# Graph layer with routed experts on one core: the closing stage handled in pieces of 256 rows

**Profile.** The page is one execution under the profiler, slowest core; times in us unless marked ns, Lnnn a source line. Parts: engine busy times, 40 slices in busy tenths (PEclk is TensorE's granted clock), DMA queues, the critical chain, the costliest instruction groups (busy, mean ns, idle before and its releaser), DMA issues.

```text
span 2982.2 us, 36431 instructions
## 1 busy us (share of the span) xinstructions
PE 2626.2 (88%) x11779; PEld 2195.2 (74%) x11779; DVE 2519.0 (84%) x2741; ACT 1659.4 (56%) x1809; POOL 204.7 (7%) x194
## 2 busy tenths in 40 slices
PE   5999999999999999999999999999999994443332
PEld 3888888888888888888888888888888883443332
DVE  7798989898989898989898989898989875876675
ACT  2455554645464555454645464546464544886665
POOL 2101010000000000000000000000001000000000
PEclk9999999999999999999999999999999997766666
DMA  8454545454545464545454545454545316999997
GB/s 184 113 170 113 169 108 170 109 156 120 153 127 155 120 161 120 155 120 146 134 134 141 133 148 133 141 126 142 133 148 126 128 71 245 378 414 413 412 413 313
DMA packets 274140, 528.96 MB, mean 177 GB/s; under 512 B 18946, under 2 KB 83522, under 8 KB 274114
## 3 DMA queue, kind: packets, MB, share of 16 engines
q1 hardware_dynamic: 190834, 328.35, 34.5%
q0 software_dynamic: 33024, 68.17, 12.9%
q10 hardware_dynamic: 50256, 132.13, 11.5%
HBM read 398.56 MB, written 130.02 MB: 177 GB/s over the span
## 4 chain that ended last, share of the span: by engine, by line
PE 81%; issue 14%; DMA 2%; POOL 1%; DVE 1%; ACT 0%; SPq 0%; POOLq 0%; DVEq 0%
PE acc L370 81%; DMA out<-in_x 1%; POOL ln_scale L352 1%; DMA l<-in_x 1%; SPq L207 0%; POOL var L348 0%; ACT out L563 0%; DVE ln_stats L856 0%; ACT x_u L570 0%; DVE x_last L853 0%; ACT out L495 0%; DVE bn_scratch L827 0%; DVE zT L688 0%; POOL out L318 0%; DVE bn_scratch L813 0%
## 5 line engine op out<-in xcount | busy, mean ns | idle before, releaser
L370 PE MATMUL acc<-t_hi,s_hi 128*128 128x512 f32 x3584 | 1397.8, 390 | 37.8 <-DVE t_lo L665 26.0
L370 PE MATMUL acc<-t_lo,s_hi 128*128 128x512 f32 x3584 | 1397.0, 390 | 0.0
L370 PE MATMUL acc<-t_hi,s_lo 128*128 128x512 f32 x3584 | 1396.5, 390 | 0.0
L370 PEld LDWEIGHTS acc<-t_hi,s_hi 128*128 128x128 f32 x3584 | 674.2, 188 | 179.3 <-issue 25.4
L370 PEld LDWEIGHTS acc<-t_hi,s_lo 128*128 128x128 f32 x3584 | 674.4, 188 | 140.6
L370 PEld LDWEIGHTS acc<-t_lo,s_hi 128*128 128x128 f32 x3584 | 674.4, 188 | 140.1
L662 DVE TENSOR_TENSOR s_lo<-l,s_hi 128x1024 fp32r<-128x1024 f32 x384 | 468.1, 1219 | 254.8 <-ACT s_hi L458 253.8
L458 ACT ACTIVATE s_hi<-l 128x1024 fp32r<-128x1024 f32 x384 | 404.6, 1054 | 337.3 <-PE acc L370 326.4
L417 PE MATMUL acc<-ident,out_u 128*128 128x128 f32 x960 | 169.9, 360 | 266.1 <-ACT out_u L563 266.1
L417 PEld LDWEIGHTS acc<-ident,out_u 128*128 128x128 f32 x960 | 163.0, 195 | 273.2 <-issue 273.2
L477 ACT ACTIVATE t_hi<-zT 128x1024 fp32r<-128x1024 f32 x192 | 201.4, 1049 | 121.2 <-DVE zT L625 121.2
(11 more groups left out here) (86 smaller groups left out, 1719.4 us busy)
## 6 DMA issues: line engine op xcount, KB each, us to landing
out<-in_x POOLq DMA_DIRECT2D x128, 512.0 KB, 5.6
l<-in_L_gnn_expert_w SPq DMA_DIRECT2D x64, 1024.0 KB, 5.5
l<-in_x SPq DMA_DIRECT2D x63, 1024.0 KB, 6.1
adj_raw<-in_adj SPq DMA_DIRECT2D x484, 128.0 KB, 4.1
outT_scratch<-out ACTq DMA_DIRECT2D x60, 1024.0 KB, 5.4
out_u<-outT_scratch SPq DMA_DIRECT2D x30, 2048.0 KB, 25.1
x_u<-in_x SPq DMA_DIRECT2D x30, 2048.0 KB, 31.2
out_y<-x_u ACTq DMA_DIRECT2D x30, 2048.0 KB, 14.1
```

Of the source, the lines that this page charges most:

```text
L370: last = pe.matmul(acc[bank_set][:, i, :], st[q][:, t, rows], mv[q][:, t, :], start=(first and t == 0 and n == 0), stop=(close and t == 1 ...
```

**Timings so far.**

- time, median of 3: 2981.66 us (2980.22 to 2982.64)
- profiled execution: 2983.94 us, span 2982.2 us
- TensorE busy: 2626.2 us, 88%
- VectorE busy: 2519.0 us, 84%
- ScalarE busy: 1659.4 us, 56%
- last product ends: 2480.64 us after the span's start
- HBM: 398.56 MB read, 130.02 MB written

**Task.**

```python
scores = x.mean(axis=1) @ router_w + router_b
top1 = jnp.argmax(scores, axis=-1)
support = jnp.einsum('bnh,bhk->bnk', x, expert_w[top1])
out = jnp.einsum('bnm,bmk->bnk', adj, support)
s  = segment_sum(out.sum(axis=1), top1, num_segments=4)
ss = segment_sum((out * out).sum(axis=1), top1, num_segments=4)
mean = s / cnt;  var = ss / cnt - mean * mean      # cnt = rows of that expert
y = (out - mean[top1]) * rsqrt(var[top1] + 1e-5) * gamma[top1] + beta[top1]
z = x + relu(y)
return (z - z.mean(-1)) / sqrt(z.var(-1) + 1e-5)
```

**Modification.** The closing stage works in pieces. Each slot's product and x lie in two separate pieces of 1 MB, with a semaphore for each; statistics, power, normalisation and stores go by 256 rows, and GpSimd makes the LayerNorm shift too. The slots have other places in SBUF: the first two are filled in four parts during the last product, as the blocks of its operands come free, and of the next two the product parts are asked for one step before the end and x at the end, as before. The last two slots take the places of the last graph's own product and x. The batch norm totals of the first 15 graphs are taken during the last product. Behind it only the last graph's own moments are added; the factors of its expert come first and release its ReLU, which starts with 256 rows, and those of all graphs are made after the first 256 rows have their statistics. The squares of the last graph's product are summed by quarters, the last quarter on VectorE. Longer removed stretches are cut in the diff to their first line, since the listing above has them.

```diff
-    x_units = x.rearrange("b (j t p) h -> (b j) p t h", j=2, p=P)
-    y_units = y.rearrange("b (j t p) h -> (b j) p t h", j=2, p=P)
+    x_pairs = x.rearrange("b (j t p) h -> (b j) p t h", t=2, p=P)
+    y_pairs = y.rearrange("b (j t p) h -> (b j) p t h", t=2, p=P)
...
-        SLOT_AT = (LSRC, ZT, SR, TR, ADJ, OUT)
-        SLOTS = len(SLOT_AT)
-        out_u = [place(f"out_u{s}", [P, C, HALF], o) for s, o in enumerate(SLOT_AT)]
-        x_u = [place(f"x_u{s}", [P, TILES, H], o + 16 * KB) for s, o in enumerate(SLOT_AT)]
-        x_last = [place(f"x_last{j}", [P, TILES, H], ADJ + j * 16 * KB) for j in range(2)]
+        def quarter(tile, i, j, u=None):
+            chunks = slice(i * HC, (i + 1) * HC) if u is None else slice(i * HC + 2 * u, i * HC + 2 * u + 2)
+            return tile[:, chunks, j * HALF:(j + 1) * HALF]
+        def part(tile, u):
+            return tile[:, 2 * u:2 * u + 2, :]
+        SLOTS = 6
+        out_pieces = [(quarter(zT, 0, 1), quarter(zT, 0, 0)), (quarter(zT, 1, 0), quarter(zT, 1, 1))]
+        out_pieces += [[place(f"out_piece{o}_{i}", [P, HC, HALF], o + i * 8 * KB)[:] for i in range(2)]
+                       for o in (SR, TR)]
+        out_pieces += [(quarter(out, 0, j), quarter(out, 1, j)) for j in range(2)]
+        X_AT = ((LSRC, LSRC + 16 * KB), (LSRC + 24 * KB, LSRC + 8 * KB), (SR + 16 * KB, SR + 24 * KB),
+                (TR + 16 * KB, TR + 24 * KB), (ADJ, ADJ + 8 * KB), (ADJ + 16 * KB, ADJ + 24 * KB))
+        x_pieces = [[place(f"x_piece{s}_{h}", [P, 2, H], o) for h, o in enumerate(pair)] for s, pair in enumerate(X_AT)]
+        bn_scratch = place("bn_scratch", [P, BANK], RAW)
+        last_junk = [place(f"last_junk{c}", [P, HALF], RAW + 2 * KB + c * KB, BF16) for c in range(HC)]
...
+            if isinstance(b, int) and b == B - 1:
+                return last_sums[:, 0, c, k:k + 1]
...
-        x_in = [sem(f"x_in{s}") for s in range(SLOTS)]
-        x_last_in = [sem(f"x_last_in{j}") for j in range(2)]
-        y_last_stored = [sem(f"y_last_stored{j}") for j in range(2)]
-        y_stored = [sem(f"y_stored{s}") for s in range(SLOTS)]
-        relu_done, tile_turned, tile_added, ln_taken, ln_aggregated, ln_var, ln_inverse, ln_ready, y_ready = (
+        x_in, y_stored = ([[sem(f"{n}{s}_{h}") for h in range(2)] for s in range(SLOTS)] for n in ("x_in", "y_stored"))
...
+                def load_out(graph, j, s, i):
+                    sp.dma_start(out_pieces[s][i], outT_blocks[graph, i, j]).then_inc(out_in[s], 16)
+                def load_rows(pair, s, h):
+                    sp.dma_start(x_pieces[s][h][:], x_pairs[pair]).then_inc(x_in[s][h], 16)
                 sp.wait_ge(lo_ready, splits_after(last, 6, 1))
                 for j in range(2):
-                    sp.dma_start(x_last[j][:], x_units[2 * last + j]).then_inc(x_last_in[j], 16)
-                def load_out(graph, j, s):
-                    sp.dma_start(out_u[s][:], outT_units[graph, j]).then_inc(out_in[s], 16)
-                def load_rows(unit, s):
-                    sp.dma_start(x_u[s][:], x_units[unit]).then_inc(x_in[s], 16)
+                    for h in range(2):
+                        load_rows(4 * last + 2 * j + h, 4 + j, h)
                 for n in range(4):
                     sp.wait_ge(out_stored[n], 16 * B)
-                sp.wait_ge(lo_ready, splits_after(last, ALL - 1, 1))
-                for s in (0, 1):
-                    load_out(s // 2, s % 2, s)
-                    load_rows(s, s)
+                for s, h, step in ((0, 0, 3), (0, 1, 4), (1, 0, 5), (1, 1, 6)):
+                    sp.wait_ge(lo_ready, splits_after(last, STEPS + step, 1))
+                    load_out(0, s, s, h)
+                    load_rows(2 * s + h, s, h)
                 sp.wait_ge(pairs_done, pairs_after(last, ALL - 2, 1))
                 for s in (2, 3):
-                    load_out(s // 2, s % 2, s)
+                    for i in range(2):
+                        load_out(1, s % 2, s, i)
                 sp.wait_ge(pairs_done, pairs_after(last, ALL - 1, 1))
                 for s in (2, 3):
-                    load_rows(s, s)
...
+                    for h in range(2):
+                        load_rows(2 * s + h, s, h)
+                for s in (4, 5):
+                    sp.wait_ge(tile_turned, (s - 3) * TILES)
+                    for i in range(2):
+                        load_out(2, s % 2, s, i)
+                    for h in range(2):
+                        sp.wait_ge(y_stored[s][h], 16)
+                        load_rows(2 * s + h, s, h)
+                with sp.Fori(0, CYCLES - 1) as i:
                     for s in range(SLOTS):
                         sp.wait_ge(tile_turned, i * (SLOTS * TILES) + (2 + s + 1) * TILES)
-                        load_out(i * 3 + (3 + s // 2), s % 2, s)
-                        sp.wait_ge(y_stored[s], i * 16 + 16)
-                        load_rows(i * SLOTS + (SLOTS + s), s)
+                        for n in range(2):
+                            load_out(i * 3 + (3 + s // 2), s % 2, s, n)
+                        for h in range(2):
+                            sp.wait_ge(y_stored[s][h], i * 16 + (32 if s > 3 else 16))
+                            load_rows(i * (2 * SLOTS) + (2 * SLOTS + 2 * s + h), s, h)
...
-                for n in range(len(PARTS)):
...
+                pool.wait_ge(bn_var, 1)
+                pool.tensor_tensor(of_last[:, 1], of_last[:, 1], minus_half[:, 0], ALU.pow).then_inc(bn_inverse, 1)
+                pool.wait_ge(bn_var, 2)
+                pool.tensor_tensor(var, var, minus_half[:], ALU.pow).then_inc(bn_inverse, 1)
+                def scale_and_shift(n, s, h):
+                    two = slice(2 * h, 2 * h + 2)
+                    pool.wait_ge(ln_var, n * 2 + (h + 1))
+                    pool.tensor_tensor(ln_scale[s][:, two], ln_var_eps[s][:, two], minus_half[:, 0, 0:2],
+                                       ALU.pow).then_inc(ln_scaled, 1)
+                    pool.wait_ge(ln_scaled, n * 2 + (h + 1))
+                    pool.tensor_tensor(ln_shift[s][:, two], ln_minus_mean[s][:, two], ln_scale[s][:, two],
+                                       ALU.mult).then_inc(ln_ready, 1)
+                for n in range(2):
+                    for h in range(2):
+                        scale_and_shift(n, 4 + n, h)
+                with pool.Fori(0, CYCLES) as i:
                     for s in range(SLOTS):
-                        inverse(i * SLOTS + (2 + s), s)
+                        for h in range(2):
+                            scale_and_shift(i * SLOTS + (2 + s), s, h)
...
-                def turn_unit(unit, rows_of):
-                    pe.wait_ge(relu_done, unit + 1)
+                def turn_unit(n, s):
+                    by_rows = isinstance(n, int) and n == 0
                     for t in range(TILES):
-                        pe.wait_ge(tile_added, unit * TILES + (t + 1))
+                        pe.wait_ge(tile_added, n * TILES + (t + 1))
                         for c in range(C):
-                            last = pe.transpose(tile_ps[t][:, c * P:(c + 1) * P], rows_of(c, t), ident[:])
+                            if by_rows and t % 2 == 0 and c == 0:
+                                pe.wait_ge(relu_done, t // 2 + 1)
+                            if not by_rows and t == 0 and c % HC == 0:
+                                pe.wait_ge(relu_done, n * 2 + (c // HC + 1))
+                            last = pe.transpose(tile_ps[t][:, c * P:(c + 1) * P],
+                                                out_pieces[s][c // HC][:, c % HC, t * P:(t + 1) * P], ident[:])
                         last.then_inc(tile_turned, 1)
-                for j in range(2):
-                    turn_unit(j, lambda c, t: out[:, c, j * HALF + t * P:j * HALF + (t + 1) * P])
-                with pe.Fori(0, UNITS // SLOTS) as i:
+                for n in range(2):
+                    turn_unit(n, 4 + n)
+                with pe.Fori(0, CYCLES) as i:
                     for s in range(SLOTS):
-                        turn_unit(i * SLOTS + (2 + s), lambda c, t: out_u[s][:, c, t * P:(t + 1) * P])
+                        turn_unit(i * SLOTS + (2 + s), s)
...
                         for c in range(HC):
                             last = act.activation(out[:, c, HALF:N], acc[(run + s) % 2][:, c, :], ACT.Copy,
                                                   accum_out=sums_of(b, c, 1))
+                            if isinstance(b, int) and c < HC - 1:
+                                last.then_inc(last_copied, 1)
                         last.then_inc(act_evac, 1)
                         return
                     act.activation(quarter(dest, i2, j2), acc[(run + s) % 2][:], ACT.Copy).then_inc(act_evac, 1)
@@ -504,6 +549,13 @@
                     act.sem_inc(carried, 1)
                     c = (n + HC) % C
                     act.activation(junk[:], out[:, c, :], ACT.Square, accum_out=sums_of(b, c, 2)).then_inc(squared, 1)
```

(216 more changed lines are left out.)

80 lines of the change are left out of this document (4 added, 76 removed).

**Forecast.** The prediction took the kernel behind the last product to be bound by DMA, with only idle queue time to win. An earlier first store (25 us) plus a shorter end (8) less extra work (1) gave 32 us, so 2949 us, range 2941 to 2961.

**After the run.** New time over old: 0.9900, so faster.

The changed kernel takes 2951.78 us (median of 4 runs, 2950.44 to 2952.6) against 2981.56 us before: a ratio of 0.9900, 95% interval 0.9883 to 0.9917, 29.8 us faster. The profiled execution has a span of 2950.0 us (2982.2 before).

What follows compares the result with a forecast made beforehand.

Steps and rivals of the forecast that it cites:

- The kernel is bound by DMA behind the product, and only its idle time counts: Behind the last product: queues move 414 GB/s at full share, so engine savings gain nothing; only idle queue time counts.
- The first store comes 25 us earlier: Behind the last product: the first store at about 2506 us instead of about 2531, 25 us earlier.
- 15 us forecast: Behind the last product: the first ReLU starts at about 2491 us instead of 2505.6, 15 us earlier.
- Filling two slots during the product saves nothing by itself: During the last product: filling two slots then only has them in by its end; no saving by itself.
- The bytes left at the first store are the same, so the time follows that store: Closing stage: six slots stay six, so bytes left at the first store are unchanged and its moment sets the time.
- At the end 8 us are saved, since the last normalisation and store are halved: Kernel end: last normalisation and store are half as long and overlap the other half's statistics, about 8 us less.
- Extra work in the last product costs 0 to 2 us: During the last product: extra DVE and ScalarE work should fit, costing 0 to 2 us.
- The rival, that twice as many transfers of half the size pull the rate down to 380 GB/s: After the first store: 176 MB at 380 instead of 414 GB/s, 38 us longer, about 2988 us; chance of slower 0.015.
- The sum: Whole kernel: 25 us in front plus 8 at the end less 1 of cost, 32 us, so 2949 us.

**Why the time fell by 30 us, and what the prediction had right and wrong.**

The main cause: in the closing stage, where outputs are normalised and stored in units of 512 rows, the DMA runs at its full rate of 414 GB/s nearly all the time, and the change shortens the stretch behind the last product in which it does not. Let the loss of a stretch be its length times (1 - rate / 414). From the evacuation (the last product is taken out of PSUM) to the end, the kernel before moved 187.0 MB and lost 46.5 us to idle DMA; the changed one moves 181.1 MB and loses 31.9 us. The two differences, 14.4 us of traffic and 14.7 us of loss, belong together: with the first two slots filled late again, one step before the end of the last product, the loss falls to 19.9 us and the traffic rises to 187.3 MB, and the time rises by only 5 us.

The prediction's steps, one by one:

**The kernel is bound by DMA behind the product, and only its idle time counts.** Right. The rate between 2600 and 2700 us was 414 GB/s in both kernels, and what is lost between 2560 us and the last 45 us is 0.9 and 0.8 us.

**The first store comes 25 us earlier.** Right: it is issued at 2503.95 us instead of 2530.32 us, 26.4 us earlier. Of these, 23.2 us are the shorter chain from the evacuation (46.4 to 23.2 us), and 3.1 us are an earlier end of the product, which the forecast did not have and no line of the diff explains. ReLU starts 14.5 us sooner after the evacuation (15 us forecast), and from it to the first store it is 16.0 us instead of 24.7. With the factors of all graphs again ahead of ReLU the kernel took 2960.4 us (first store 9.1 us later after the evacuation than in the changed kernel); with whole units of 512 rows in place of pieces of 256 it took 2957.9 us (10.1 us later).

**Filling two slots during the product saves nothing by itself.** Right, and shown: with the pieces, the order of the factors and the early request for the fifth slot's product undone, the kernel took 2967.3 us with the early filling and 2966.0 us without. Beside the early stores it is worth some 5 us (2955.4 us without it), since its traffic would then still run when the stores begin.

**The bytes left at the first store are the same, so the time follows that store.** This step failed. These windows run from the issue of the first store to the end, in the kernel before, in the changed one, and in the changed one with the old refill conditions (the last figure is GB/s):

```profile
2530.32:2982.20 451.88, 169.93 (x960) 162.96 (x960) 320.38 (x553) 316.09 (x364) 31.24 (x31) 0.67 0.98 390
```

```profile
2503.95:2950.00 446.05, 189.13 (x988) 174.55 (x988) 339.15 (x631) 324.59 (x370) 56.08 (x126) 0.67 0.99 392
```

```profile
2503.31:2957.60 454.29, 190.42 (x988) 174.64 (x988) 339.19 (x631) 323.90 (x370) 56.33 (x126) 0.67 0.98 388
```

The bytes are nearly the same, 176.2, 174.9 and 176.3 MB, but the time that they take is not: 451.9, 446.1 and 454.3 us. What sets it is the order of the refills. The first transfers behind the idle stretch are not stores: the fifth slot's product, 2 MB, is asked for at 2498.80 us, 5 us ahead of the first store, as soon as the tiles of the last graph's first 512 rows are turned, because in the new places it takes over the space of their product, and its x that of their x. Before, this product waited for the first unit's store and the x for the second's. With just those two conditions put back, and the first store at the same moment, the kernel took 2960.7 us, 9 to 11 us slower, and lost 13.4 us between the first store and 2560 us instead of 6.6. So with the early first store but without the new order of refills the front brings some 17 us (14.5 us of traffic ahead of the evacuation and 2.9 us less lost up to 2560 us), not 25; with it, 27. This gain was in the diff and no term of the sum had it.

**At the end 8 us are saved, since the last normalisation and store are halved.** The size was not right, and neither was the reason: 2.1 us less are lost in the last 45 us (18.2 to 16.1 us), and with whole units of 512 rows again it is just as little, 15.9 us. Normalising and storing did become shorter: from the last unit's first addition to the end it is 19.3 us instead of 23.7 before (22.1 with whole units). But the addition no longer waits for x, as before,

```profile
2958.54 1.22 DVE L853 TENSOR_TENSOR x_u<-x_u,acc 128x1024 f32<-128x1024 f32 x1 [3.63 <-DMA x_u<-in_x]
```

but 4.7 us for TensorE, since a tile is turned only when all its features are through the ReLU, and the last unit's ReLU is now cut in two by the normalisation of the unit before it. From that ReLU to the end it is 29.0 us with pieces and 29.0 us with whole units. With the last unit's ReLU by 256 rows it was 26.5 us in the trace, though the median time fell by only 1 us, inside the spread.

**Extra work in the last product costs 0 to 2 us.** It cost nothing that can be seen: from 2405 us to the product's end TensorE was busy 75.62 of 75.64 us before and 72.48 of 72.50 us in the changed kernel, though VectorE had the totals of 15 graphs to take there from 2456.9 us on.

**The rival, that twice as many transfers of half the size pull the rate down to 380 GB/s,** did not come true: 414 GB/s between 2600 and 2700 us with pieces of 2 MB and of 1 MB. The Trainium skill, "DMA: Bandwidth & Descriptors", section "Rules for kernel authors", asks for at least 1 MiB per DMA for the highest bandwidth; the trace agrees as far as it goes, since 1 MB pieces kept 414 GB/s, and no run here has smaller ones in this stage.

The sum was 25 us in front and 8 at the end less 1 of cost, 32 us (2981.66 us less 32 is 2949.7 us, given as 2949). It came out near the measured 29.8 us by luck, because two misses cancelled: the end gave 2 us and not 8, and the refills, which it left out, made the front 27 us of traffic and loss together, where with the old refill conditions it gives some 17.

What stays open: with early filling, pieces, order of the factors and both refill conditions undone the kernel still took 2968.9 us, 11 us less than the one before on the same chip. So these four parts account for some 19 of the 30 us, and their single effects (5, 8, 10 and 11 us) do not simply add up. The first store of that kernel comes 38.7 us after the evacuation instead of 46.4, as the moments of all features are made in one pass and the totals do not wait for the last graph, and it loses 15.7 us in the last 45 us instead of 18.2. That this makes the 11 us was read from the traces and not tested.

**What to carry to other kernels.**

In a stage bound by transfers, write down bytes and lost time separately from the moment the stage begins: here moving traffic ahead paid only where something else kept the queue fed once it was done (5 us beside the early stores, nothing without them). Look for every request that waits for more than the buffer it overwrites; giving the fifth slot's refills the space of the one unit that frees it was worth as much here (11 us) as the whole order of the factors (10 us). When cutting work into pieces, cut every step of the chain along the same axis: here one step that still wanted all features kept the end as long as it was with whole units, 29.0 us from the last ReLU on.

**What the runs showed of the hardware that was not expected.**

GpSimd's power -1/2 takes time by the element of a partition, and more than the other small operations of the chain (the multiply of 2 elements right behind it takes 0.20 us):

```profile
L384 POOL TENSOR_TENSOR ln_mean_etc<-ln_mean_etc,minus_half 128x2 f32<-128x2 f32 x64 | 44.5, 696 | 387.8 <-DVE ln_mean_etc L976 387.8
...
L378 POOL TENSOR_TENSOR by_expert_of<-by_expert_of,minus_half 128x32 f32<-128x32 f32 x1 | 5.4, 5429 | 0.0
L376 POOL TENSOR_TENSOR of_last<-of_last,minus_half 128x8 f32<-128x8 f32 x1 | 1.8, 1762 | 184.3 <-DVE of_last L902 184.3
```

That is 0.70 us for 2 elements, 1.76 us for 8 and 5.43 us for 32 (columns: busy us, mean ns), about 0.16 us for each element more; the kernel before had 1.01 us for 4 and 2.92 us for 16. Before, two of 16 elements stood ahead of the first ReLU, 5.8 us together; in the changed kernel only that of the last graph's 8 does, 1.8 us.
